# A three-layer graph network kernel: other preparation ahead of the build loop, and the first scale found on TensorE

## What was changed

- The column and weight of an edge, and its row, are packed in blocks of 16 edges with other arithmetic, in two halves, and each half is stored as it is ready; POOL converts the columns, and ACT no longer takes part.
- The shifted copy of dst is not loaded again: one matmul with a shifted identity moves the 200 first entries by one partition. The order in which windows are built is even ones first, then odd ones.
- x is loaded by the SP queue in an even and an odd part; the small weight loads are issued by ACT.
- Mean and variance come from 98 `bn_stats` instructions. Subtracting the mean, scaling and the relu become one ACT instruction for each of 98 tiles of 64 columns, the first sixteen ahead of the loop and the rest in it. The transposes of the normalised x move into the loop as well.
- The first maximum over partitions is taken by two small matmuls and a DVE reduction in place of POOL's `partition_all_reduce`. Upper parts start at group 30, and a lower part follows its upper part by two groups.
- In the loop ACT copies each window's keys once more before PE turns them. In the last layer x and the output move in three pieces a stretch.

The core of the diff:

```diff
+def pair_at(place):
+
+    return 2 * place if place < EVENS else 2 * (place - EVENS) + 1
...
+        pk_words = pk.rearrange("p c f -> p (c f)")
+        pk_row = pk_words.bitcast(F32).rearrange("p (c f) -> p c f", f=2 * GRAN)[:, :, 0:GRAN]
+        pk_half = pk_words.bitcast(F16).rearrange("p (c f) -> p c f", f=4 * GRAN)
+        pk_column, pk_weight = pk_half[:, :, 2 * GRAN:3 * GRAN], pk_half[:, :, 3 * GRAN:4 * GRAN]
...
+        SCALE_AT = 2 * BLOCKS + 2
+
+        def parts_at(k):
+
+            n = k - SCALE_AT
+            if n == 2:
+                return (0, 1)
+            return (n // 2,) if n % 2 == 0 and 2 <= n // 2 < CH else ()
...
-            sp.wait_ge(s["before_cleared"], 1)
-            for a, b in ((0, 112), (112, EP - 1)):
-                sp.dma_start(dst_before[a + 1:b + 1], edge_rows(dst)[a:b]).then_inc(s["before_loaded"], 16)
...
+            sp.wait_ge(s["x_padded"], 1)
+            sp.dma_start(msg_rows[:, 0:EVENS - 1, :], pairs(x, 0)).then_inc(s["x_even_loaded"], 16)
+            sp.dma_start(msg_rows[0:REST, EVENS - 1, :], last_pair(x)).then_inc(s["x_even_loaded"], 16)
+            sp.dma_start(msg_rows[:, EVENS:WT, :], pairs(x, 1)).then_inc(s["x_odd_loaded"], 16)
+            for half in range(2):
+                sp.wait_ge(s["edges_packed"], half + 1)
+                sp.wait_ge(s["columns_kept"], half + 1)
+                words = slice(half * EC, (half + 1) * EC)
+                for r in (slice(0, 112), slice(112, EP)):
+                    sp.dma_start(edges_dram.rearrange("(p c) -> p c", p=EP)[r, words], pk_words[r, words]).then_inc(
+                        s["edges_stored"], 16)
+
...
+            load_stretch(0, 1)
+            with sp.Fori(1, SB) as i:
+                load_stretch(i, 1)
+            load_stretch(0, 2)
+            load_x(0)
+            for st in range(1, SB):
+                load_stretch(st, 2)
+                store_out(st - 1)
+                load_x(st)
+            store_out(SB - 1)
+            sp.wait_ge(s["out_stored"], 48 * SB)
...
+            pool.wait_ge(s["constants_made"], 1)
+
+            nc.gpsimd.affine_select(out=shift, in_=ones[0:EP, 0:EP], compare_op=ALU.is_equal, fill=0.0, base=1,
+                                    pattern=[[-1, EP]], channel_multiplier=1).then_inc(s["shift_made"], 1)
...
+            for half in range(2):
+                c = slice(half * FAN // 2, (half + 1) * FAN // 2)
+                pool.wait_ge(s["columns_cut"], half + 1)
+                nc.gpsimd.tensor_copy(pk_column[:, c, :], by_units(e5)[:, c, :]).then_inc(s["columns_kept"], 1)
...
-                if k == 2 * BLOCKS + 1:
-                    share_peak(0)
...
-            dve.wait_ge(s["before_loaded"], 32)
-            dve.wait_ge(s["constants_made"], CONSTANTS)
+            v.tensor_copy(firsts, by_units(dst_t)[:, :, 0]).then_inc(s["firsts_made"], 1)
...
+            dve.wait_ge(s["firsts_shifted"], 1)
+            v.tensor_tensor(rises[:, 0:FAN], firsts, ps[0:EP, 0, 0:FAN], ALU.subtract).then_inc(s["rises_made"], 1)
+            for n in range(1, GROUPS):
+                node_steps(n)
 
 
             dve.wait_ge(s["src_loaded"], 32)
-            v.tensor_scalar(e1, src_t, 3, None, ALU.bitwise_and).then_inc(s["low_bits_cut"], 1)
-            v.tensor_scalar(e2, src_t, 4, None, ALU.bitwise_and).then_inc(s["low_bits_cut"], 1)
-            v.tensor_scalar(e3, src_t, float(HSRC), None, ALU.is_ge)
-            link(v.tensor_scalar(e4, src_t, 8, None, ALU.logical_shift_right), dve)
-            link(v.scalar_tensor_tensor(pk_half[:, :, 2], e3, -float(LP), e4, ALU.mult, ALU.add), dve)
-            link(v.tensor_scalar(e4, src_t, 3, HI - 1, ALU.logical_shift_right, ALU.bitwise_and), dve)
-            link(v.scalar_tensor_tensor(e5, e3, float(HI), e4, ALU.mult, ALU.add), dve)
-            link(v.scalar_tensor_tensor(pk_row[:, :, 0], dst_t, float(HI * HROWS), e5, ALU.mult, ALU.add), dve)
-            dve.wait_ge(s["bits_scaled"], 2)
-            v.tensor_tensor(pk_half[:, :, 3], e1.bitcast(F32), e2.bitcast(F32), ALU.mult).then_inc(s["edges_packed"], 1)
...
+            for half in range(2):
+                c, units = slice(half * EC // 2, (half + 1) * EC // 2), slice(half * FAN // 2, (half + 1) * FAN // 2)
+                v.tensor_scalar(e5[:, c], src_t[:, c], 9, None, ALU.logical_shift_right).then_inc(s["columns_cut"], 1)
+                v.tensor_scalar(e4[:, c], src_t[:, c], 3, HI * HROWS - 1, ALU.logical_shift_right, ALU.bitwise_and)
+                v.tensor_scalar(e1[:, c], src_t[:, c], 3, None, ALU.bitwise_and)
+                link(v.tensor_scalar(e2[:, c], src_t[:, c], 4, None, ALU.bitwise_and), dve)
+
+                link(v.tensor_scalar(e2[:, c].bitcast(F32), e2[:, c], 32.0 * 255 / 4, 32.0, ALU.mult, ALU.add), dve)
+                v.scalar_tensor_tensor(pk_row[:, units, :], by_units(dst_t)[:, units, :], float(HI * HROWS),
+                                       by_units(e4)[:, units, :], ALU.mult, ALU.add)
+                v.scalar_tensor_tensor(pk_weight[:, units, :], by_units(e1)[:, units, :], 0.25,
+                                       by_units(e2.bitcast(F32))[:, units, :], ALU.add, ALU.mult).then_inc(s["edges_packed"], 1)
...
-            sq = parts[:].rearrange("p k c -> p (k c)").bitcast(F32).rearrange("p (k d) -> p k d", d=D)
-            mean, var, inv, tmp = (stat[:, j, :] for j in range(4))
-
-            link(v.tensor_reduce(mean, msg[:], AX.X, ALU.add), dve)
-            link(v.tensor_scalar(mean, mean, LN_SUM_TO_MEAN, None, ALU.mult), dve)
-
-            both = (slice(0, HALF_T), slice(HALF_T, KT))
-            for t in both:
-                v.tensor_tensor(msg[:, t, :], msg[:, t, :], mean[:, t].unsqueeze(2).to_broadcast([P, HALF_T, D]),
-                                ALU.subtract).then_inc(s["x_centred"], 1)
-            for w, t in enumerate(both):
-                dve.wait_ge(s["squares_made"], w + 1)
-                last = v.tensor_reduce(var[:, t], sq[:, t, :], AX.X, ALU.add)
+            for n in range(3):
+                find_starts(n)
+
+            less, var, inv, tmp = (stat[:, j, :] for j in range(4))
+            counted = halves_seen.rearrange("p k (two j) -> p j two k", two=2)
+            for t, loaded, count in zip(BOTH, ("x_even_loaded", "x_odd_loaded"), (32, 16)):
+                dve.wait_ge(s[loaded], count)
+                for k in range(t.start, t.stop):
+                    last = v.bn_stats(halves_seen[:, k, :], msg[:, k, :])
+                if t.start == 0:
+                    for n in range(3, 5):
+                        find_starts(n)
             link(last, dve)
+
+            v.tensor_tensor(var, counted[:, 2, 0, :], counted[:, 2, 1, :], ALU.add)
+            link(v.tensor_tensor(tmp, counted[:, 1, 0, :], counted[:, 1, 1, :], ALU.subtract), dve)
+            link(v.scalar_tensor_tensor(tmp, tmp, D / 4.0, tmp, ALU.mult, ALU.mult), dve)
+            link(v.tensor_tensor(var, var, tmp, ALU.add), dve)
             v.tensor_scalar(var, var, LN_SUM_TO_MEAN, EPS, ALU.mult, ALU.add).then_inc(s["variance_made"], 1)
+            v.tensor_tensor(less, counted[:, 1, 0, :], counted[:, 1, 1, :], ALU.add)
+            for n in range(5, GROUPS):
+                find_starts(n)
             dve.wait_ge(s["root_made"], 1)
             link(v.reciprocal(inv, inv), dve)
 
@@ -685,11 +743,8 @@
             link(v.tensor_tensor(tmp, tmp, var, ALU.mult), dve)
             link(v.tensor_scalar(tmp, tmp, -0.5, 1.5, ALU.mult, ALU.add), dve)
             link(v.tensor_tensor(inv, inv, tmp, ALU.mult), dve)
-            h0 = parts[:].rearrange("p k c -> p (k c)").bitcast(F32).rearrange("p (k d) -> p k d", d=D)
-            for t in both:
-                v.scalar_tensor_tensor(h0[:, t, :], msg[:, t, :], 0.0,
-                                       inv[:, t].unsqueeze(2).to_broadcast([P, HALF_T, D]), ALU.max,
-                                       ALU.mult).then_inc(s["h0_made"], 1)
+            v.scalar_tensor_tensor(less, less, -0.5, inv, ALU.mult, ALU.mult).then_inc(s["norm_made"], 1)
+            dve.wait_ge(s["constants_made"], CONSTANTS)
...
+                if l:
+                    dve.wait_ge(s["peak_shared"], l)
+                else:
+                    dve.wait_ge(s["peak_spread"], 1)
+                    c[1] = ps[:, 2, P:P + 1]
...
-                if k >= 2 and k % 2 == 0 and k // 2 - 1 < BLOCKS:
+                if k >= 3 and k % 2 == 1 and k // 2 - 1 < BLOCKS:
                     keep_message(k // 2 - 1)
-                if k == 2 * BLOCKS:
+                if k == SCALE_AT - 1:
                     find_peak(0, BLOCKS, BLOCKS)
-                if k == 2 * BLOCKS + 1:
+                if k == SCALE_AT:
+                    dve.wait_ge(s["peak_turned"], 1)
+                    v.tensor_reduce(scal[0:1, 0, 7:8], ps[0:1, 2, 0:P], AX.X, ALU.max).then_inc(s["peak_row"], 1)
+                if k == SCALE_AT + 1:
                     make_scale(0)
```

(194 more changed lines are left out.)

68 lines of the change are left out of this document (29 added, 39 removed).

## What the kernel has to compute

```python
h = jnp.maximum(_layernorm(x, axis=-1), 0.0)      # (x - mean) / sqrt(var + 1e-5)
row, col = src, dst
for l in range(3):
    def mlp(z):
        return jnp.maximum(z @ W1[l] + b1[l], 0.0) @ W2[l] + b2[l]
    agg = jax.ops.segment_sum(mlp(h[col]), row, num_segments=12500)
    h = mlp(h + agg)
return x + (h @ Wf + bf)
```

## Baseline

| | before |
|---|---|
| median of 3 runs | 2341.54 us (2338.38 to 2344.8) |
| the profiled execution | 2342.1 us, span 2340.2 us |
| PE busy, share of the span | 2121.7 us, 91% |
| DVE busy, share of the span | 1538.9 us, 66% |
| ACT busy, share of the span | 630.6 us, 27% |
| POOL busy, share of the span | 643.3 us, 27% |
| first matmul of the build loop (L1220) starts | 98.18 us |
| mean granted TensorE clock | 0.957 of 2.4 GHz |

### Its profile

The page is one execution under the profiler, slowest core; times in us unless marked ns, Lnnn a source line. Parts: engine busy times, 40 slices in busy tenths (PEclk is TensorE's granted clock), DMA queues, the critical chain, the costliest instruction groups (busy, mean ns, idle before and its releaser), DMA issues.

```text
span 2340.2 us, 39510 instructions
## 1 busy us (share of the span) xinstructions
PE 2121.7 (91%) x15860; PEld 1165.6 (50%) x15860; DVE 1538.9 (66%) x1580; ACT 630.6 (27%) x1489; POOL 643.3 (27%) x286
## 2 busy tenths in 40 slices
PE   3353677999999999999997999999999999999998
PEld 3243344555555555555554555555555555555554
DVE  6897777999999999975556344344434544444444
ACT  4454444555555555541120000000011000000000
POOL 1475544776677766640000000000000000000000
PEclk8696777999999999999999999999999999999999
DMA  6443544666666666663243444354435454554542
GB/s 164 129 109 79 158 124 122 183 198 194 182 180 198 197 182 180 189 191 96 69 138 110 124 151 141 110 161 147 139 111 165 147 162 143 151 167 140 163 149 69
DMA packets 331511, 346.02 MB, mean 148 GB/s; under 512 B 21111, under 2 KB 303436, under 8 KB 330875
## 3 DMA queue, kind: packets, MB, share of 16 engines
q1 hardware_dynamic: 328206, 334.51, 49.1%
q0 software_dynamic: 3168, 9.63, 1.5%
HBM read 254.16 MB, written 89.89 MB: 147 GB/s over the span
## 4 chain that ended last, share of the span: by engine, by line
PE 68%; DVE 21%; issue 5%; DMA 3%; POOL 1%; ACT 1%; SPq 1%; DVEq 0%; POOLq 0%; ACTq 0%
PE ps L1337 44%; PE ps L1244 11%; DVE arena L697 11%; DVE arena L705 4%; PE ps L1220 4%; PE ps L1239 3%; PE ps L1299 2%; PE ps L1291 2%; PE ps L1315 1%; DVE arena L736 1%; DMA arena<-counts_dram 1%; POOL arena L583 1%; DVE arena L744 1%; DMA arena<-in_src_dram 1%; DMA counts_dram<-arena 1%
## 5 line engine op out<-in xcount | busy, mean ns | idle before, releaser
L1337 PE MATMUL ps<-arena,parts 128*128 128x448 fp8e4 x5488 | 1053.0, 353 | 11.9 <-DVE arena L823 11.9
L1337 PEld LDWEIGHTS ps<-arena,parts 128*128 128x128 f16 x5488 | 534.8, 98 | 530.7 <-issue 43.5
L583 POOL TENSOR_TENSOR arena<-arena,weight_now 128x416 int32<-128x416 int32 x196 | 541.8, 2764 | 331.9 <-DVE arena L697 324.3
L807 DVE TENSOR_SCALAR arena<-arena 128x3136 uint16<-128x3136 uint16 x196 | 191.5, 977 | 623.3 <-PE ps L1337 616.7
L1244 PE MATMUL ps<-arena,parts 128*128 128x448 fp8e4 x2744 | 577.0, 363 | 0.0
L697 DVE TENSOR_TENSOR arena<-row_iota,key_now 128x4096 f16<-128x4096 f16 x196 | 448.0, 2286 | 0.0
L1244 PEld LDWEIGHTS ps<-arena,parts 128*128 128x128 f16 x2744 | 273.4, 100 | 311.1 <-issue 109.8
L1050 ACT ACTIVATE arena<-ps 128x800 uint16<-128x800 f32 x392 | 332.3, 875 | 141.3 <-PE ps L1220 130.2
L1220 PE MATMUL ps<-arena 128*128 128x53 fp8e4 x6272 | 208.2, 190 | 129.5 <-POOL arena L583 66.5
L1220 PEld LDWEIGHTS ps<-arena 128*128 128x128 f16 x6272 | 191.9, 99 | 202.4 <-DVE arena L697 132.6
L1113 ACT ACTIVATE arena<-ps,b1s 128x448 f32<-128x448 f32 x42 | 26.6, 634 | 942.5 <-PE ps L1291 942.5
(11 more groups left out here) (121 smaller groups left out, 1134.8 us busy)
## 6 DMA issues: line engine op xcount, KB each, us to landing
arena<-counts_dram SPq DMA_DIRECT2D x294, 784.0 KB, 4.5
counts_dram<-arena SPq DMA_DIRECT2D x784, 100.0 KB
h_dram<-parts SPq DMA_DIRECT2D x1, 3136.0 KB, 12.6
msg<-in_x_dram POOLq DMA_DIRECT2D x1, 3072.0 KB, 18.3
edges_dram<-arena SPq DMA_DIRECT2D x1, 2800.0 KB
arena<-in_x_dram SPq DMA_DIRECT2D x6, 448.0 KB
out_dram<-arena SPq DMA_DIRECT2D x6, 448.0 KB
arena<-in_dst_dram SPq DMA_DIRECT2D x1, 1400.0 KB
```

The costliest lines, as they stand in the source:

```text
L583: nc.gpsimd.tensor_tensor(pairs, pairs, weight_now[:, h * HW:(h + 1) * HW].unsqueeze(2).to_broadcast([P, HW, WORDS // 2]), ALU.mult).then_ ...
L807: v.tensor_scalar(spread[:, c % WIDE, 0, :].bitcast(U16), packed, 0x0F0F, None, ALU.bitwise_and)
L1337: last = t.matmul(ps[:, b, 0:NB], parts[:, c * CK + k, :], spread[:, c % WIDE, b // 2, at:at + NB].bitcast(F8), start=start, stop=stop)
```

## Expected

DVE was taken to set the pace ahead of the loop and in it, with PE's long tail following; 31 us (preparation) + 14 (first scale) - 5 (ACT) = 40 us less gave 2301 us, range 2285 to 2318 us.

## Timing with the edit

Run time went down by 3.6%.

The kernel after takes 2257.63 us (median of 4 runs, 2256.61 to 2259.67) against 2343.12 us before in the same comparison (4 runs). The ratio is 0.9639, with a 95% interval from 0.9623 to 0.9656: 85.5 us less. The forecast was 2301 us, so the gain is about twice the forecast one.

A forecast was written before the change was run, and what follows sets the result against it.

The forecast's parts named there:

- the preparation: Ahead of the build loop: packing, statistics and normalising shortened, so that the steady loop starts at 69 in place of 99.72 us, 31 us less.
- the sum: Whole kernel: 31 + 14 - 5 = 40 us less, so 2301 us.
- the matmuls and the delay of two groups: Around the first scale: 5.83 and 5.57 us of issue beside POOL's all-reduce and DVE's waits for upper parts; about 14 us less.
- the first thirty groups: Build loop: the change was said to act ahead of the loop and on its first thirty groups.
- a steady loop 31 us earlier: Start of the build loop: steady work from 69 us in place of 99.72 us, 31 us less.
- 5 us for turns: First groups of the loop: 5 us taken off for turns in which DVE waits for ACT and its added small instructions.
- not 90: First groups: ACT, busy 57.56 of 102 us before, was expected to come to about 90.
- packing was ready: Ahead of the loop: blocks of 16 remove slow writes; 17 us for both halves from about 20 us, ready at 38 us.
- the 98 statistics instructions: Ahead of the loop: one reduction over x of 6.60 us, cut into 98 instructions, estimated at 14 us.
- the norm was ready: Ahead of the loop: with the start search and the small steps, the norm was expected at about 59 us.
- The way to end slower: First groups: ACT rather than DVE sets the pace, preparation's gain lost in PE waits and lower clock; 2350 us; slower: chance 0.02.

## Looking back

### Why the prediction was right in the preparation and wrong in the sum

**The main cause of the outcome.** Of the 85.5 us, 48.5 us come from one point of order: DVE makes the lower part of a chunk of messages two groups after ACT's upper part, and not in the same group. With this alone taken back the kernel took 2306.13 us in place of 2257.63; with this alone put into the kernel before, it took 2295.64 us in place of 2344.22. Before, DVE stopped in each of 14 groups until PE had multiplied the group, ACT had read the product and ACT had made the upper part, 54.2 us of waiting in all, and could not prepare PE's next group meanwhile. A pair of groups took 13.2 us and not 9.56 us.

**The step that failed.** I wrote that around the first scale "the matmuls and the delay of two groups should take away about 14 us". The wait that I named was the right one, but the term was mis-sized: the two together gave 55 us (48.5 and 6.7). I also wrote that the change acts on the first thirty groups; the lower parts run in every second group up to group 54, and the delay paid there too. I took the term from the chain of waits between 196 and 262 us, where the two long issue pieces of 5.83 and 5.57 us stand out, and treated the wait of DVE for upper parts as part of the same disturbance. But the edit of the loop concerns 14 lower parts, one in every second group, and the trace has them between 226.8 and 396 us. Two rows that the forecast did not use have the price (the kernel before, 200 us to 400 us in two windows; the columns are busy PE, weight load, DVE, ACT, POOL, then clock, DMA, GB/s):

```profile
200.00:300.00 100.00, 52.23 (x649) 34.32 (x650) 70.44 (x71) 39.89 (x99) 46.16 (x21) 0.69 0.44 120
300.00:400.00 100.00, 70.76 (x666) 40.05 (x665) 71.99 (x68) 39.58 (x96) 49.06 (x19) 0.76 0.47 128
```

DVE, full in every later window of the loop, is busy 71.99 of 100 us between 300 and 400 us, long after the scale. The two rows hold 57.6 us of idle DVE, close to the 55 us that the two parts gave, and the profile's page of the kernel before shows the hole as well, in its row of DVE over 40 slices of 58.5 us each, with four sevens from 176 to 410 us:

```profile
DVE  6897777999999999975556344344434544444444
```

The waits of the first parts, scaled up, would have come near too: the first three sum to 14.9 us, 9.1 us of them in the first, which POOL's stall also lengthened; the other two average 2.9 us, and fourteen of that kind make an estimated 41 us.

**Part of the size is the clock.** In the stalled groups PE waits, its granted clock falls (0.76 of 2.4 GHz on average from 300 to 400 us), and the work that DVE then waits for takes longer: with the delay taken back, the same 14 matmuls took 4.78 us in one group and 2.66 us in the one before it. From those two and the products of the same groups (1.60 and 0.83 us) I estimate 2.9 us of longer matmuls in a pair of 13.5 us, against 3.9 us by which the pair is longer. By this the wait starts the loss and the clock makes up most of its size. No run held the clock fixed, so this split is an estimate. That the low clock follows from the order is shown: with only the order changed in the kernel before, it was 1.00 from 260 us on. The Trainium skill, "TensorE: Matmul & The Clock Gate", Part 1, says that the array's clock has two levels, 1.2 GHz after idling and 2.4 GHz when busy. The trace agrees: in the kernel before with only the order changed, the granted clock was 0.50 of 2.4 GHz from 220 to 240 us, when PE came out of its wait for POOL and was busy 8.35 of 20 us, and 1.00 from 260 us on.

**The preparation.** I had forecast a steady loop 31 us earlier, less 5 us for turns in which ACT, with its small normalising instructions, holds DVE up. The long comparison of group 2 came 29.3 us earlier and that of group 26 26.7 us, so 2.6 us were lost and not 5, and mostly not turn by turn as forecast: 1.8 us of them are one wait of DVE for PE's messages at 77.7 us. The chain of waits has eight of ACT's normalising instructions (2.63 us from 69.94 us) ahead of it:

```profile
69.94 2.63 ACT parts L1092 x8
...
73.18 2.04 PE ps L1318 x2
...
77.90 1.56 PE ps L1326 x8
79.48 0.70 DVE msg L778
```

ACT was busy 77.7 us of 102, not 90. With the delay of the lower parts and the maximum on TensorE both taken back, what was left gave 31.4 us. The single steps: packing was ready at 39.2 us (forecast 38), the 98 statistics instructions took 12.4 us (14), the norm was ready at 58.9 us (59). Packing came from passes of the same kind in the trace of the kernel before. The 14 us were a guess from one reduction of 6.6 us, as that kernel has no `bn_stats`; that the norm came within 0.1 us of the forecast is in part luck, as packing was 1.2 us late and the statistics 1.6 us short.

**The maximum.** With the first maximum found by POOL's all-reduce again, and nothing else taken back, the kernel took 2264.38 us: 6.75 us were lost, and only once. In the kernel before, 13.6 us passed between the end of a gather issue on POOL and its next weighing (206.56 to 220.18 us), so about half of that did not show in the time; I take it that groups which DVE had already prepared hid it, but no run separates this. The Trainium skill, "GPSIMD Engine Reference", section 2.1, tells of a code load of about 6 us at the first call of a newly loaded routine, with no instruction of its own in the profile. The trace agrees in size: in the kernel before, 5.83 us without an instruction stand ahead of the all-reduce. After it, 6.73 us without an instruction stand before POOL's next ordinary one in the run with the all-reduce put back. That either gap is a load of code is not shown.

**The way to end slower** (ACT sets the pace of the first groups, and the gain is lost again) did not happen: DVE was busy 101.42 of 102 us there.

**The range** of 2285 to 2318 us covered errors in the terms that I had, but not a term that was read from the first of the fourteen groups to which the edit applies.

### What to carry to other kernels

When two engines work in program order and each takes part of a chain, a step that needs the other engine's result of the same turn can stop both; one turn of delay was enough here to make 48 us vanish, and two gave no more. Count how often an edited line runs, find its first and last instruction in the trace, and sum its waits over all of that stretch before sizing the edit. Look in the profile for a full engine that is suddenly only 70% busy beside a low TensorE clock: a busy PE at half clock hides such a hole.

### What the runs showed of the hardware that I had not expected

- Ninety-eight `bn_stats` instructions over 64 columns each take 127 ns apiece in a row (50 in 6.33 us), although the profile gives each a length of 214 ns; their records overlap. With 12.4 us they cost a little less than the two reductions of 6.7 us each that they replace (mean and squares); the subtraction between those, 6.8 us, went to ACT.
- DVE's one-input packing instructions (1600 columns, from int32) took 0.98 us, but one in each half took 2.2 to 2.3 us. Both times POOL's cast of the columns was at work, and the long one started during the cast and ended 0.8 to 0.9 us after it. In the first half the cast took 4.02 us, and two more DVE instructions that started during it kept their 0.98 us. The timeline of POOL and then of DVE in the second half:

```profile
30.59 2.21 POOL L596 CAST arena<-hT 125x1600 f16<-125x1600 int32 x1 [5.41 <-DVE hT L699]
```

```profile
31.35 2.31 DVE L701 TENSOR_SCALAR arena<-arena 125x1600 int32<-125x1600 int32 x1
33.58 0.98 DVE L702 TENSOR_SCALAR arena<-arena 125x1600 int32<-125x1600 int32 x1
```

The two long ones cost 2.5 us in all. No run shows why.
